# Recurrent state update: decay and r read from PSUM, most products k times v made by GpSimd

## The diff under test

A state row becomes 128 long: the initial value and the first 127 products. The value after the last token of the first half, which the second half starts from, is made apart from it, by a small VectorE instruction for each chunk (`wkv_carry`) from the last state, the last decay and the last product. The decay is written by ScalarE into two PSUM banks, four rows of 128 at a time, and a chunk is scanned in two instructions of 512 elements. r is read where TensorE left it in PSUM, without a copy to SBUF. VectorE makes the products of chunks 0 and 1 of the first half; GpSimd makes the other 14. The second half's shift `sx` and its mixing input `xx1` are made by GpSimd and ScalarE, and TensorE multiplies `xx1` alone where it multiplied `xa` and `sx` with two sets of weights. There are 8 state buffers, and PSUM banks are dealt out anew.

```diff
-NS = 6
+NO_DECAY = 200.0
+DVE_KV = 2
+SROWS = 4
+NS = 8
...
             def front_w1(h):
-                for s in range(SL):
-                    pe.wait_ge(xa_ready, NH * SL)
-                    for ps, lo, hi in parts:
-                        mm(ps, maa_w1[:, s, lo:hi], xa[:, s, h * T + 1:(h + 1) * T + 1], start=(s == 0), stop=False)
-                    pe.wait_ge(sx_ready, h * SL + s + 1)
-                    for ps, lo, hi in parts:
-                        last = mm(ps, maa_w1x[s][:, lo:hi], sx[:, s, toks(h)], start=False, stop=(s == SL - 1))
+                pe.wait_ge(xx1_ready, 1)
+                for s in range(SL):
+                    mm(ps[:, 0:T], maa_w1[:, s, 0:P], xx1[:, s, :], start=(s == 0), stop=(s == SL - 1))
+                for s in range(SL):
+                    last = mm(ps[DD:DD + DM, T:2 * T], maa_w1[:, s, P:NMIX * DM], xx1[:, s, :], start=(s == 0), stop=(s == SL - 1))
...
             def wkv_scan(h, c):
-                pieces = GP if h == 0 and c == 0 else 1
-                for g in range(pieces):
-                    dve.wait_ge(decay_ready, (h * SL + s) * GP + (g + 1) * GP // pieces)
-                    cols = slice(g * CROWS * HROW // pieces, (g + 1) * CROWS * HROW // pieces)
-                    v.tensor_tensor_scan(st[:, cols], w[:, cols], st[:, cols], 0.0, ALU.mult, ALU.add).then_inc(scanned, GP // pieces)
+                if h * NCH + c < DVE_KV:
+                    dve.wait_ge(kv_ready, c + 1)
+                else:
+                    dve.wait_ge(pool_kv_ready, h * NCH + c + 1 - DVE_KV)
+                dve.wait_ge(decay_ready, n + 1)
+                for lo in range(0, CROWS, SROWS):
+                    st = states[:, buf(h, c), lo:lo + SROWS, :].rearrange("p a t -> p (a t)")
+                    v.tensor_tensor_scan(st, decay_bank[n % 2][:, :], st, 0.0, ALU.mult, ALU.add).then_inc(scanned, 1)
+
+            def wkv_carry(c):
+                v.scalar_tensor_tensor(carry[:, c, :], states[:, buf(0, c), :, T - 1], last_decay[:, s:s + 1],
+                                       last_kv[:, s, gp * CROWS:(gp + 1) * CROWS], ALU.mult, ALU.add).then_inc(carried, 1)
...
             def wkv_prod(h, c, n=1):
-                r_row = r_sb[:, s, toks(h)].unsqueeze(1).to_broadcast([P, n * CROWS, T])
+                r_row = slots(front_bank(h, "r"))[:, s, :].unsqueeze(1).to_broadcast([P, n * CROWS, T])
...
             def td_decay(h, s):
-                for g in range(GP):
-                    a(decay[:, s, g * SL:(g + 1) * SL, 1:HROW], rate[:, s, :].unsqueeze(1).to_broadcast([P, SL, T]), ACT.Exp, scale=-1.0).then_inc(decay_ready, 1)
+                n = h * SL + s
+                act.wait_ge(rate_ready, n + 1)
+                if n == 1:
+                    act.wait_ge(mixed[MIX_R], 1)
+                if n >= 2:
+                    act.wait_ge(scanned, (n - 1) * (G // GP) * GP)
+                a(slots(decay_bank[n % 2]), rate[:, h, s, 0:T].unsqueeze(1).to_broadcast([P, SROWS, T]), ACT.Exp, scale=-1.0).then_inc(decay_ready, 1)
...
+            def products(h, c):
+                s, gp = divmod(c, G // GP)
+                pool.wait_ge(k_ready, KEYS_READY[h])
...
+                freed = h * NCH + c - NS
+                if freed >= 0:
+                    pool.wait_ge(reduced, freed // (G // GP) + 1)
+                g_.tensor_tensor(*kv_operands(h, c), ALU.mult).then_inc(pool_kv_ready, 1)
...
-            for c in range(NS):
+            for c in range(NCH):
                 row0(0, c)
-            for c in range(NCH):
-                keep_last(c)
-                if c + NS < NH * NCH:
-                    row0(*divmod(c + NS, NCH))
+            products(0, 2)
+            front_shift()
+            last_products()
+            products(0, 3)
+            front_input()
+            for c in range(4, NCH):
+                products(0, c)
+            for c in range(4):
+                row0(1, c)
+                products(1, c)
             ln_power(0, ln2_var, ln2_rstd, lvar2_ready, lrstd2_ready)
+            for c in range(4, 6):
+                row0(1, c)
+                products(1, c)
             pool.wait_ge(xc_ready, 1 + SL)
             g_.tensor_tensor(sx2[:, :, 0], xc[:, :, 0], xc[:, :, 1], ALU.subtract).then_inc(sx2_first_ready, 1)
-            for c in range(NCH + NS, NH * NCH):
-                row0(*divmod(c, NCH))
+            for c in range(6, NCH):
+                row0(1, c)
+                products(1, c)
             ln_power(1, ln2_var, ln2_rstd, lvar2_ready, lrstd2_ready)
```

More of the change, by code:

```diff
@@ L68, in sem @@
             return ctx.enter_context(nc.semaphore(name))
-        states = sb("states", P, NS, CROWS, HROW)
+        states = sb("states", P, NS, CROWS, T)
         wqk = states[:, 0:1, :, :].rearrange("p b r t -> p (b r t)")[:, 0:NH * 2 * P].rearrange("p (c d) -> p c d", d=2 * P)
@@ L115, in xattn_rwkv_kernel @@
         xx = xm[MIX_G]
-        rate = inv_diag
-        k_sb, v_sb, r_sb, gate = (sb(n, P, SL, TOK) for n in ["k_sb", "v_sb", "r_sb", "gate"])
-        decay = sb("decay", P, SL, CROWS, HROW)
+        rate = sb("rate", P, NH, SL, HROW)
+        k_sb, v_sb, gate = (sb(n, P, SL, TOK) for n in ["k_sb", "v_sb", "gate"])
+        xx1 = sb("xx1", P, SL, T)
+        last_decay, last_kv = sb("last_decay", P, SL), sb("last_kv", P, SL, D)
         vrep = sb("vrep", P, G, SL, TOK)
@@ L130, in xattn_rwkv_kernel @@
         gate_w, gate_b, yw = th_ffn[:, :, :].rearrange("p a (c t) -> p (a c) t", t=TOK), bonus, bonus_v
-        th_flat = th_ffn[:, :, :].rearrange("p a n -> p (a n)")
-        maa_w1x = [th_flat[:, s * NMIX * DM:(s + 1) * NMIX * DM] for s in range(SL - 1)] + [ctx_in[:, 0, 0:NMIX * DM]]
         wfk_x = w_proj["Wv"]
@@ L144, in xattn_rwkv_kernel @@
         bank = [ctx.enter_context(nc.psum_tensor(f"bank{i}", [P, 512], F32)) for i in range(8)]
-        reduce_bank, head_bank, wo_bank, xcT_bank, fill_bank = bank[3], bank[4], bank[5], bank[6], bank[7]
-        w1_bank = reduce_bank
+        reduce_bank, head_bank, wo_bank, xcT_bank, fill_bank = bank[3], bank[4], bank[7], bank[6], bank[7]
+        decay_bank = (bank[1], bank[5])
         mean_of, var_of = head_bank[:, T:2 * T], xcT_bank[:, 0:T]
-        fr_bank, fv_bank = (bank[2], xcT_bank), (bank[7], bank[2])
-        fk_bank = (bank[0], bank[1], bank[3], bank[4])
-        shift_bank = bank[2]
+        fr_bank, fv_bank = (bank[0], xcT_bank), (bank[5], bank[1])
+        fk_bank = (bank[2], bank[7], bank[3], bank[4])
+        shift_bank = wo_bank
         FV_COLS = (slice(0, E - LAST_COLS), slice(E - LAST_COLS, E))
@@ L179, in xattn_rwkv_kernel @@
         xa_prev_ready = sem("xa_prev_ready")
-        xa_ready, sx_ready, w1x_ready = sem("xa_ready"), sem("sx_ready"), sem("w1x_ready")
+        xa_ready, sx_ready, sx1_ready, sx1_scaled, xx1_ready = (sem(n) for n in ["xa_ready", "sx_ready", "sx1_ready", "sx1_scaled", "xx1_ready"])
         xx_ready, ha_ready, hb_ready = sem("xx_ready"), sem("ha_ready"), sem("hb_ready")
@@ L185, in xattn_rwkv_kernel @@
         xm_ready = [sem(f"xm{f}_ready") for f in range(NMIX)]
-        tw_ready, rate_ready, decay_ready = sem("tw_ready"), sem("rate_ready"), sem("decay_ready")
-        k_ready, v_ready, r_ready = sem("k_ready"), sem("v_ready"), sem("r_ready")
+        tw_ready, rate_ready, decay_ready, last_decay_ready = sem("tw_ready"), sem("rate_ready"), sem("decay_ready"), sem("last_decay_ready")
+        k_ready, v_ready = sem("k_ready"), sem("v_ready")
         gate_ready, gate_w_ready = sem("gate_ready"), sem("gate_w_ready")
+        pool_kv_ready, last_kv_ready = sem("pool_kv_ready"), sem("last_kv_ready")
         kv_ready, row0_ready, scanned, carried, prod_ready, reduced = (sem(n) for n in [
@@ L206, in xattn_rwkv_kernel @@
             "relu_ready", "kk_ready", "fr_filled", "th_ffn_ready", "fv_filled", "gated_ffn", "out_ready"])
-        DRAINED = {"xnT": (xa_ready, SL), "w1": (ha_ready, 1), "w1b": (hb_ready, 1), "v": (v_ready, 1), "k0": (k_ready, 1), "r": (ru_ready, SL),
+        DRAINED = {"xnT": (xa_ready, SL), "w1": (ha_ready, 1), "w1_1": (hb_ready, 2), "w1b": (hb_ready, 1), "v": (v_ready, 1), "k0": (k_ready, 1), "r": (ru_ready, SL),
                    "td1": (tw_ready, 1), "td2": (rate_ready, SL), "g": (gate_ready, 1), "fk": (relu_ready, 1)}
@@ L215, in xattn_rwkv_kernel @@
         KEYS_READY = (2, 3)
+        MIXES = [f"m{f}" for f in range(NMIX)]
         def drained(h, use):
@@ L219, in drained @@
                 return k_ready, KEYS_READY[h]
+            if use == "w1" and h > 0:
+                return DRAINED["w1_1"]
+            if use in MIXES and biased(h, MIXES.index(use)):
+                f = MIXES.index(use)
+                return mix_biased[f], (h + 1 - FIRST_BIASED[f]) * SL
             s, per = DRAINED[use]
@@ L233, in xattn_rwkv_kernel, with kv_operands @@
         FIRST_BIASED = [1, 1, 1, 1, 0]
+        def kv_operands(h, c):
+            s, gp = divmod(c, G // GP)
+            now = slice(h * T, (h + 1) * T - 1)
```

(144 more changed lines are left out.)

5 lines of the change are left out of this document (removed), and 6 rows, old and new, of the table FRONT_BANKS.

## The program it belongs to

```python
xa = _ln(x, ln1_w, ln1_b)
sx = jnp.concatenate([state[:, 1:2] - xa[:, :1], xa[:, :-1] - xa[:, 1:]], axis=1)
xxx = jnp.tanh((xa + sx * maa_x) @ maa_w1).reshape(b, l, 5, DM)
xxx = jnp.einsum('blfd,fde->blfe', xxx, maa_w2)
xm = xa[:, :, None] + sx[:, :, None] * (maa_stack + xxx)
...
w = jnp.exp(-jnp.exp(time_decay + jnp.tanh(xw @ td_w1) @ td_w2)).reshape(b, l, h, s_)
...
def step(s, rkvw):
    r_t, k_t, v_t, w_t = rkvw
    a = k_t[..., :, None] * v_t[..., None, :]
    out = jnp.einsum('bhi,bhij->bhj', r_t, u * a + s)
    s = a + w_t[..., :, None] * s
    return (s, out)
```

## The kernel as it stood

| | before |
|---|---|
| median of 3 runs | 165.84 us (164.52 to 166.13) |
| profiled execution, its own time | 164.09 us |
| its span on the slowest core | 162.0 us |
| TensorE busy | 146.4 us (90%) |
| VectorE busy | 117.2 us (72%) |
| ScalarE busy | 71.6 us (44%) |
| GpSimd busy | 33.1 us (20%) |

### Profiler output for the unedited kernel

The page is one execution under the profiler, slowest core; times in us unless marked ns, Lnnn a source line. Parts: engine busy times, 40 slices in busy tenths (PEclk is TensorE's granted clock), DMA queues, the critical chain, the costliest instruction groups (busy, mean ns, idle before and its releaser), DMA issues. The chain is left out here.

```text
span 162.0 us, 2359 instructions; the slowest of 8 cores (156.4 to 162.0 us)
## 1 busy us (share of the span) xinstructions
PE 146.4 (90%) x880; PEld 102.3 (63%) x880; DVE 117.2 (72%) x148; ACT 71.6 (44%) x175; POOL 33.1 (20%) x38
## 2 busy tenths in 40 slices
PE   7499899899999999999999679995899759999993
PEld 5246684589569857899579346375877105557752
DVE  0006536799099999979999998999999963426704
ACT  3013822201488613655989626617954103513410
POOL 0000601120002000700439960060960000010000
PEclk9969999987999999999999996999999969999999
DMA  5999999993000000000441000000000000000102
GB/s 110 237 274 304 342 349 320 336 336 154 4 0 2 0 4 0 0 0 21 105 104 33 0 0 0 0 4 0 0 4 0 0 0 0 4 0 4 59 6 65
DMA packets 6027, 12.89 MB, mean 80 GB/s; under 512 B 928, under 2 KB 3872, under 8 KB 4992
## 3 DMA queue, kind: packets, MB, share of 16 engines
q1 hardware_dynamic: 6016, 12.74, 25.9%
HBM read 11.16 MB, written 0.52 MB: 72 GB/s over the span
## 5 line engine op out<-in xcount | busy, mean ns | idle before, releaser
L766 DVE TENSOR_TENSOR_SCAN states<-decay,states 128x1032 f32<-128x1032 f32 (+1 forms) x17 | 36.1, 2163 | 0.4 <-ACT decay L986 0.3
L753 DVE TENSOR_TENSOR states<-vrep,k_sb 128x1024 f32<-128x1024 f32 (+1 forms) x11 | 18.6, 1692 | 4.2 <-ACT vrep L994 4.2
L776 DVE TENSOR_TENSOR states<-states,r_sb 128x2048 f32<-128x2048 f32 (+1 forms) x9 | 18.3, 2043 | 0.0
L1207 POOL COPY states<-carry 128x8 f32<-128x8 f32 x8 | 11.6, 1452 | 13.1 <-PE bank L454 13.0
L454 PE MATMUL bank<-states,heads 128*32 128x512 f32 x64 | 10.4, 660 | 4.0 <-DVE states L776 4.0
L1196 POOL TENSOR_TENSOR ln_rstd<-ln_var,half_neg 128x1 f32<-128x1 f32 x4 | 4.3, 1068 | 47.9 <-DVE ln_var L806 36.0
L1212 POOL COPY carry<-states 128x8 f32<-128x8 f32 x8 | 10.7, 1340 | 15.2 <-DVE states L766 15.2
L406 PE MATMUL bank<-xm,Wv 128*128 128x128 f32 x64 | 9.3, 314 | 0.3 <-issue 0.3
L406 PEld LDWEIGHTS bank<-xm,Wv 128*128 128x128 f32 x64 | 8.9, 227 | 0.6 <-issue 0.5
L986 ACT ACTIVATE decay<-inv_diag 128x512 f32<-128x512 f32 x16 | 9.1, 638 | 0.1
L1042 ACT ACTIVATE xm<-bank,consts 128x128 f32<-128x128 f32 x24 | 6.8, 381 | 5.3 <-PE bank L397 5.3
(11 more groups left out here) (156 smaller groups left out, 276.3 us busy)
## 6 DMA issues: line engine op xcount, KB each, us to landing
Wv<-in_Wv SPq DMA_DIRECT2D x1, 1024.0 KB, 10.8
Wk<-in_Wk SPq DMA_DIRECT2D x1, 1024.0 KB, 13.1
Wr<-in_Wr SPq DMA_DIRECT2D x1, 1024.0 KB, 15.3
Wg<-in_Wg SPq DMA_DIRECT2D x1, 1024.0 KB, 17.9
Wo<-in_Wo SPq DMA_DIRECT2D x1, 1024.0 KB, 20.2
Wfk<-in_Wfk SPq DMA_DIRECT2D x1, 1024.0 KB, 22.6
Wfr<-in_Wfr SPq DMA_DIRECT2D x1, 1024.0 KB, 25.7
Wfv<-in_Wfv SPq DMA_DIRECT2D x1, 1024.0 KB, 27.4
```

The source lines that it names most:

```text
L753: v.tensor_tensor(st, v_rows, k_row, ALU.mult).then_inc(kv_ready, n)
L766: v.tensor_tensor_scan(st[:, cols], w[:, cols], st[:, cols], 0.0, ALU.mult, ALU.add).then_inc(scanned, GP // pieces)
L776: v.tensor_tensor(st, st, r_row, ALU.mult).then_inc(prod_ready, n)
L1207: g_.tensor_copy(states[:, buf(h, c), :, 0], first).then_inc(row0_ready, 1)
```

## Timing with the edit

The kernel now needs 3.0% more time.

The changed kernel takes 170.36 us (median of 4 runs), the kernel before 165.99 us beside it: ratio 1.030, 95% interval 1.023 to 1.037. It is slower by 3%. The profiled execution of the changed kernel took 170.06 us, with a span of 168.2 us on its slowest core.

What follows compares the result with a forecast made beforehand. VectorE was taken to set the pace from 86 us; about 9 us leave it there, with the gain bounded by TensorE's 7.4 us open time and none before 80 us: 165.8 - 7.3 = 158.5 us, range 154 to 164.

Steps and rivals of the forecast that it cites:

- I count no gain before 80 us: Up to about 80 us: TensorE is full and the second half's first projection ends about when it did, so gain zero.
- GpSimd should mostly run freely: GpSimd's products beside VectorE: with decay and r in PSUM, little hold-up; about 2.5 to 3 us for a chunk.
- a second term: VectorE's own work: 16.3 us of products lost, about 3 us of carries and scan starts gained, shrinking by about 13 us.
- TensorE's 7.4 us bound what is won: From 86 us: about 9 us of products leave VectorE, but TensorE's open time of 7.4 us limits the gain.
- a wait of the late GpSimd products for the layernorm: Second half, chunks 4 to 7: they still wait for the first half's layernorm, costing some of the gain, no size given.
- The sum of 7.3 us: Whole kernel: the total gain forecast, all after 80 us, taking 165.8 us to 158.5 us.
- The rival: GpSimd's chunk takes 4 us or more, mixing input 4 us late, second-half scans wait: 169 us; slower by over 1%: 0.11.

## Afterwards

### Why the prediction was wrong

**The main cause.** The new order of the work leaves TensorE standing twice, and behind both waits it comes back at the lower clock. In the first half TensorE's next work after the mixing input's projection is the sum over the bonus product. VectorE finished that product at 59.7 us in the kernel before, and at 65.7 us in the changed one; TensorE waited 4.76 us, its granted clock was 0.50 (1.2 of 2.4 GHz) from 60 to 72 us, and the next four groups of matmuls took 12.9 us instead of 7.8. With eight idle matmuls put into that wait, and nothing else, those four groups took 7.8 us again and the kernel 165.48 us, ratio 1.003 in place of 1.030. So most of the loss goes when the clock behind the wait is held up, with the wait left as it is. A second loss, told below, comes later in the kernel and overlaps with it.

The Trainium skill's page "TensorE: Matmul & The Clock Gate", section "What's actually happening", says that the clock is set by how busy TensorE has been recently. This trace agrees: from 66 to 72 us it was 0.50, behind 6 us in which TensorE was busy for 1.24, and 1.00 on the slowest core with the idle matmuls, behind 6 us in which it was busy for 4.81.

**"I count no gain before 80 us" is the step that failed.** The mixing input and its projection came when the prediction said (ready at 58.2 us for a forecast of 59; the projection ended at 61.05 us, before at 61.93). But the prediction stopped there and did not ask what TensorE needs next. On VectorE the bonus product had been put behind two carries, a product with r and a scan. The stage up to 80 us was counted as zero, and TensorE left it 9.1 us late, 8.2 us when the 0.9 us later start of that core is taken off. For what comes behind it the prediction counted 7.3 us of gain; the changed kernel won back 2.9 us there (late by 9.1 us at 78 us, by 6.2 us at the end).

**"GpSimd should mostly run freely" was right, and only half of the question.** GpSimd's chunk took 2.37 us (forecast 2.5 to 3) and was rarely held up (its longest took 2.80 us). The prediction did not ask who waits for GpSimd. VectorE's instructions with two or more SBUF operands did: beside back-to-back GpSimd products two carries took 2.41 us instead of 0.36, the bonus product 2.82 instead of 0.66, the mix 2.82 instead of 0.68. This is also where most of a second term went: VectorE's own work was to shrink by about 13 us, and its busy time fell by 4.9 us (117.2 to 112.3). Two carries, the bonus product, a mix and two later instructions took about 8.5 us longer in all beside GpSimd's products than the same ones elsewhere. With GpSimd's products held back over that stretch, bonus and mix took 0.67 and 0.69 us and TensorE's wait fell from 4.76 to 2.63 us, so half of the wait was this; what remained of it was the new order and the carries. The Trainium skill's page "SBUF — State Buffer", section "Who interferes with whom", says that a VectorE instruction with two SBUF inputs contends with a GpSimd instruction that reads SBUF, and that one with at most one SBUF input does not, outside its two-port modes. The trace agrees on both: scan and product with r, with one operand in PSUM, took 2.33 and 2.29 us beside the same GpSimd products, as they did without them.

With the products held back and the bonus product moved to the front as well, TensorE's first wait was gone, and it waited 5.46 us one stage later, for a mix that VectorE could not finish beside the delayed products: 168.32 us, ratio 1.020. GpSimd's products have to run somewhere, and where VectorE's short instructions met them, each waited for about one of them (two carries 4.61 us).

**"TensorE's 7.4 us bound what is won" after 86 us: a second loss stood in the way.** The prediction took the idle time of TensorE there as what could be won. VectorE did become lighter, and won 3.7 us back by 107 us. But the last decay of the second half now goes into a PSUM bank that an earlier scan must have left, and ScalarE waited 9.0 us for it with the layernorm's rows in line behind it; TensorE waited 4.40 us for those rows. With that one decay written after the rows and nothing else changed, the rows came 3.2 us sooner; the ratio was 1.004 (0.994 to 1.015), but it rests on two of twelve executions. With the idle matmuls already there the same edit brought the ratio from 1.003 to 0.993. The prediction named a wait of the late GpSimd products for the layernorm, not this wait of the layernorm for a scan.

**The sum of 7.3 us** was a bound by TensorE's idle time, taken as the gain itself, and no run came near it. With both edits (the idle matmuls, and the last decay written after the rows) the kernel is faster than before by 0.7% (ratio 0.993, interval 0.988 to 0.997), about 1.2 us.

**The rival** of the prediction, 169 us through a GpSimd chunk of 4 us or more, gave nearly the right time by luck, for a cause that did not occur: the chunk took 2.37 us, the mixing input was not late, and VectorE's scans stood idle for 4.0 us in all, 2.1 of them where a GpSimd product had just ended.

What stays open: no kernel without any hold-up of VectorE by GpSimd was run, so how much of the difference between the 1.2 us won with both edits and the 7.3 us forecast lies in it is not shown. The idle matmuls hold the clock up on some cores and not on others, and why is not shown either.

### What to carry to other kernels

When work moves off a full engine, follow the in-order list of the other full engine past the stage that was changed: the question is what it needs next, and whether that now comes later. A wait of some microseconds on TensorE is to be priced with the slower matmuls behind it, here 5.1 us for a wait of 4.8; idle matmuls into an unused half of a bank took that part back on the slowest core while the wait itself stayed. If GpSimd is given a long run of work, count the instructions of VectorE with two SBUF operands that fall into it, and keep those that TensorE waits for out of it.

### What the runs showed of the hardware that was not expected

- A VectorE instruction with two SBUF operands got in between two GpSimd products, not ahead of them: a carry of 8 elements, 0.2 us by itself, cost about 2.3 us each where two of them met products of 2.35 us (4.59 us for two).
- The clock's share of the loss can exceed the wait's: 5.1 us of slower matmuls behind a wait of 4.76 us.
- GpSimd's product of 1016 elements took 2.35 us and VectorE's 1.19 us, a factor of 1.97. The Trainium skill's "GPSIMD Engine Reference", section "Elementwise — side-by-side cycle accounting", gives 1.96 for an fp32 addition of 2048 elements; the trace agrees.
